# Moving the probability blocks of an attention kernel through DRAM: two stores and four loads in place of 16 transfers

**Profiler page.** How to read it: one execution, slowest core, us unless ns; L and a number is a source line. 1 busy time by engine, 2 the same in 40 slices (tenths; PEclk the granted TensorE clock), 3 DMA queues, 4 the chain that set the end, 5 groups by cost and what they waited for, 6 DMA issues and landing times.

```text
span 828.1 us, 15838 instructions
## 1 busy us (share of the span) xinstructions
PE 820.7 (99%) x4730; PEld 721.5 (87%) x4730; DVE 449.4 (54%) x761; ACT 446.7 (54%) x1301; POOL 536.9 (65%) x556
## 2 busy tenths in 40 slices
PE   8999999999999999999999999999999999999998
PEld 7888888988899888988889888998889888898887
DVE  6976544355634656245553555346562455626683
ACT  6856564464726555364644647356553546437632
POOL 1587777467875768756685578757687567865440
PEclk9999999999999999999999999999999999999999
DMA  9403322122211323123231222113230232311102
GB/s 312 136 17 101 112 80 67 55 92 67 94 36 59 98 68 97 25 70 97 75 96 54 90 68 92 38 54 97 69 97 25 70 97 68 107 42 46 47 18 89
DMA packets 50917, 64.59 MB, mean 78 GB/s; under 512 B 10864, under 2 KB 36848, under 8 KB 49872
## 3 DMA queue, kind: packets, MB, share of 16 engines
q1 hardware_dynamic: 50608, 63.81, 25.0%
q10 hardware_dynamic: 288, 0.52, 0.2%
HBM read 44.37 MB, written 4.19 MB: 59 GB/s over the span
## 4 chain that ended last, share of the span: by engine, by line
PE 89%; ACT 4%; SPq 3%; DMA 2%; DVE 2%; issue 1%; ACTq 0%; DVEq 0%
PE w_ps L1235 41%; PE o_ps L1235 35%; PE s_ps L1271 6%; PE s_ps L1277 6%; SPq L352 2%; ACT p_blocks L671 2%; ACT p_blocks L622 1%; DMA wo_raw<-ctx_dram 1%; DMA pT<-p_blocks 1%; PE w_ps L1292 0%; ACT kT L622 0%; PE s_ps L1235 0%; PE w_ps L1334 0%; DVE stats L935 0%; DVE p L1026 0%
## 5 line engine op out<-in xcount | busy, mean ns | idle before, releaser
L550 POOL TENSOR_SCALAR picked<-codes 128x256 f32<-128x256 int32 x112 | 126.3, 1128 | 19.2 <-POOL level L553 15.6
L515 POOL TENSOR_TENSOR p<-pos_raw,mask_add 128x1024 f32<-128x1024 f32 x32 | 69.9, 2185 | 104.5 <-ACT p_blocks L671 104.0
L671 ACT ACTIVATE p_blocks<-p,neg_max 128x128 f32<-128x128 f32 x248 | 96.1, 389 | 51.6 <-DVE neg_max L1028 43.0
L553 POOL TENSOR_TENSOR level<-level,picked 128x256 f32<-128x256 f32 x112 | 88.7, 792 | 20.8 <-POOL picked L550 20.8
L487 POOL TENSOR_TENSOR ring_lo<-k_raw,ring_hi 128x256 fp32r<-128x256 f32 x105 | 76.5, 741 | 27.4 <-ACT ring_hi L622 24.5
L622 ACT ACTIVATE ring_hi<-k_raw 128x256 fp32r<-128x256 f32 x105 | 38.7, 412 | 103.0 <-POOL k_raw L477 103.0
L1051 DVE TENSOR_TENSOR resid<-o_ps,resid 128x512 f32<-128x512 f32 x102 | 68.6, 685 | 43.3 <-PE o_ps L1235 43.1
L1235 PE MATMUL w_ps<-ctx_hi,ring_hi 128*128 128x512 f32 x210 | 84.7, 403 | 0.5 <-ACT kT L622 0.5
L1235 PE MATMUL w_ps<-ctx_hi,ring_lo 128*128 128x512 f32 x210 | 82.0, 391 | 0.0
L1235 PE MATMUL w_ps<-ctx_lo,ring_hi 128*128 128x512 f32 x210 | 81.7, 389 | 0.0
L622 ACT ACTIVATE p_blocks<-p_blocks,row_scale 128x128 f32<-128x128 f32 x248 | 77.0, 390 | 0.0
(11 more groups left out here) (235 smaller groups left out, 2295.2 us busy)
## 6 DMA issues: line engine op xcount, KB each, us to landing
pT<-p_blocks SPq DMA_DIRECT2D x480, 32.0 KB, 1.8
wv_raw<-wv_dram SPq DMA_DIRECT2D x8, 1024.0 KB, 4.8
q_raw<-q_dram SPq DMA_DIRECT2D x32, 256.0 KB, 3.3
wo_raw<-wo_dram SPq DMA_DIRECT2D x32, 256.0 KB, 3.9
k_raw<-k_dram SPq DMA_DIRECT2D x15, 512.0 KB, 3.5
resid<-x_dram SPq DMA_DIRECT2D x2, 1024.0 KB, 10.9
pos_raw<-pos_dram SPq DMA_DIRECT2D x32, 64.0 KB, 3.8
out_dram<-resid SPq DMA_DIRECT2D x7, 256.0 KB, 2.0
```

What stands on the lines that cost most here:

```text
L515: pool.tensor_tensor(p[:, :, :], pos, mask_add[:, :, :], ALU.add).then_inc(bias_done, 1)
L550: then(pool.tensor_scalar((level if code == 0 else picked)[:, :], codes[:, :], float(code), NF4[code], match, ALU.mult))
L553: then(pool.tensor_tensor(level[:, :], level[:, :], picked[:, :], ALU.add))
L671: e = act.activation(out(b), p[:, b, :].rearrange("p (k c) -> p k c", c=Q), ACT.Exp, bias=neg_max[:, b:b + 1], accum_out=prob_sum[:, b:b + 1])
```

**Starting point.**

| what | us |
|---|---|
| time, median of 3 runs (lowest, highest) | 829.47 (828.86, 829.69) |
| the profiled execution, its own time | 830.24 |
| the profiled execution, span of the trace | 828.1 |
| TensorE matmul busy | 820.7 |
| GpSimd, VectorE, ScalarE busy | 536.9, 449.4, 446.7 |
| TensorE busy in the stretch 256.70 to 354.00 (97.30) | 97.30 |
| 480 issues of `pT<-p_blocks`, median from issue to landing | 1.8 |

**Task.**

```python
x = rmsnorm(hidden_states, ln_weight)
h_q = (x @ w_q.T).reshape(b, lq, H, DH)
h_k = (key_value_states @ w_k.T).reshape(b, lk, H, DH)
h_v = (key_value_states @ w_v.T).reshape(b, lk, H, DH)
score = jnp.einsum('bqhd,bkhd->bhqk', h_q, h_k) + position_bias[None]
score = jnp.where(m, score, -jnp.inf)
score = jnp.where(m, softmax(score), 0.0)
attn = jnp.einsum('bhqk,bkhd->bqhd', score, h_v).reshape(b, lq, H * DH)
out = hidden_states + attn @ w_out.T
```

**Change tried.** From head 1 on, the turned blocks are stored in a DRAM scratch tensor, one store of 256 KB for each of VectorE's two turns; after the store, four loads of 128 KB bring them to `pT`. ScalarE's exponentials wait for the two stores in place of the transfers into `pT`. Head 0 is turned by TensorE as before, and the semaphore counts are adapted. `NQ` is 4.

```diff
+STORE = 16
+LOADS = 16 * NQ
...
+    blocks_d = nc.dram_tensor("blocks_dram", (2, P, 2, B, Q), f32, kind="Internal").ap()
...
+        blocks_stored = [sem(f"blocks_stored{i}") for i in range(2)]
...
-            def move_blocks(keys):
-                for k in keys:
-                    for i in range(NQ):
-                        sp.dma_start(pT[Q * k:Q * (k + 1), i, :, :],
-                                     p_blocks[Q * i:Q * (i + 1), k, :, :]).then_inc(pT_loaded, 16)
+            def move(h):
+                for pair in range(2):
+                    sp.wait_ge(p_turned_done, 2 * h + pair + 1)
+                    if pair == 0:
+                        sp.sem_inc(sp_passed, 1)
+                        sp.wait_ge(pT_loaded, LOADS * h)
+                    sp.dma_start(blocks_d[pair], p_blocks[:, 2 * pair:2 * pair + 2, :, :]).then_inc(blocks_stored[pair], STORE)
+                sp.wait_ge(attn_done, 2 * h)
+                sp.sem_inc(sp_passed, 1)
+                for pair in range(2):
+                    sp.wait_ge(blocks_stored[pair], STORE * (h + 1))
+                    for k in range(2):
+                        at = 2 * pair + k
+                        sp.dma_start(pT[Q * at:Q * (at + 1), :, :, :],
+                                     blocks_d[pair, :, k, :, :].rearrange("(i r) b c -> r i b c", i=NQ)).then_inc(pT_loaded, 16)
...
                     if not final:
-                        sp.wait_ge(p_turned_done, 2 * h + 1)
-                        sp.sem_inc(sp_passed, 1)
-                        sp.wait_ge(attn_done, 2 * h)
-                        move_blocks((0, 1))
-                        sp.wait_ge(p_turned_done, 2 * h + 2)
-                        move_blocks((2, 3))
+                        move(h)
...
-                if hf == 0 and out is by_blocks and not (isinstance(h, int) and h == 0):
-                    act.wait_ge(pT_loaded, 16 * NQ * NQ * h)
+                if hf == 0 and out is by_blocks:
+                    for pair in range(2):
+                        act.wait_ge(blocks_stored[pair], STORE * h)
...
-                pe.wait_ge(pT_loaded, 16 * NQ * NQ * h)
+                pe.wait_ge(pT_loaded, LOADS * h)
```

More of the change, by code:

```diff
@@ L398, in _ @@
             sp.wait_ge(ctx_lo_done, SPLITS)
+            for pair in range(2):
+                sp.sem_inc(blocks_stored[pair], STORE)
             def group(g, last):
@@ L879, in even_head @@
                     copy_values(g + 1, 3, r, loop_banks)
+            act.wait_ge(pT_loaded, LOADS)
             with act.Fori(0, GROUPS - 1) as g:
@@ L893, in _ @@
                 split_wo(i, PAIRS, last_wo_hi)
-            act.wait_ge(pT_loaded, 16 * NQ * NQ * (H - 1))
+            for pair in range(2):
+                act.wait_ge(blocks_stored[pair], STORE * (H - 1))
             for hf in range(2):
@@ L1130, in _ @@
                 dve.tensor_copy(pT[:, :, hf * HB:(hf + 1) * HB, :],
-                                s_ps[hf][:, :, :].rearrange("p b (i c) -> p i b c", c=Q)).then_inc(pT_loaded, 8 * NQ * NQ)
+                                s_ps[hf][:, :, :].rearrange("p b (i c) -> p i b c", c=Q)).then_inc(pT_loaded, LOADS // 2)
             dve.sem_inc(p_turned_done, 2)
@@ L1383, in _ @@
             pe.wait_ge(ctx_lo_done, SPLITS)
-            pe.wait_ge(pT_loaded, 16 * NQ * NQ)
+            pe.wait_ge(pT_loaded, LOADS)
             def odd_head(g, j, last):
@@ L1488, in _ @@
                 output(b, wo_hi, wo_lo)
-            pe.wait_ge(pT_loaded, 16 * NQ * NQ * (H - 1))
+            pe.wait_ge(pT_loaded, LOADS * (H - 1))
             for hf in range(2):
```

**Forecast.** The prediction took TensorE to set the time; three pauses of 0.2 + 0.9 + 0.4 = 1.5 us, counted as 1.9 with delayed matmuls beside them, would go, giving 827.6 us, range 826.8 to 829.0.

**Outcome.** About level: a run takes 0.21% less time than it did.

The changed kernel takes 827.93 us (median of 20 runs, 827.68 to 828.75), the kernel before 829.75 us in the same comparison (20 runs, 828.69 to 830.96). The ratio is 0.9979, with a 95% interval of 0.9973 to 0.9986: 1.2 to 2.2 us faster. The profiled execution took 828.08 us and its span is 826.2 us.

A forecast was written before the change was run, and what follows sets the result against it.

The forecast's parts named there:

- TensorE sets the time and only three pauses can be given back: TensorE, busy without a break in middle groups, regains only pauses of 0.2 and 0.9 us (first group), 0.4 us (last group).
- The sum: All three TensorE pauses go: 0.2 + 0.9 + 0.4 = 1.5 us; with delayed matmuls beside them, 1.9 us.
- Fewer issues bring the blocks sooner: On SyncE, ten of sixteen issues per head go and a DRAM trip is added; six of some 0.5 us remain.
- The last load lands about 8 us after the turn: In each changed head, the last of four loads lands about 8 us after the turn, instead of 12 to 14.
- the 12 to 14 us that I set against it: Landing time after the turn claimed for the last of the old kernel's sixteen transfers per head.
- the 2.0 and 2.9 taken from other transfers: DRAM trip: two stores land about 2.0 us after their issue, the loads about 2.9 us after theirs.
- the 0.5 us an issue that I took: SyncE's time for each of six issues per head, some 0.5 us, estimated from other transfers.
- ScalarE, waiting for the stores alone, comes free still earlier: Before its exponentials ScalarE waits only for the two stores, so it comes free before the last load's 8 us.
- Slower, if the trip through DRAM takes 15 us: Stores and loads hinder each other or weight loads; TensorE waits about 1 us in some 30 heads: about 858 us; chance 0.05.

**Why the prediction was right.**

The main cause: in the old kernel SyncE issued the sixteen transfers of a head in a chain of 0.63 us a piece, and in three heads of four the last one landed only 0.3 to 1.8 us before ScalarE's next exponentials, which had to wait for it. In the first pass of the loop and in the last group single issues took up to 1.3 us longer than the usual 0.59, and single landings up to 1.7 us longer than the usual 1.8. That used up the spare time; ScalarE's exponentials began late, and TensorE paused for what they feed. In the last group the steps fit together: an issue took 0.89 us longer where about 0.5 us was spare, ScalarE waited 2.22 us in place of the changed kernel's 1.74, and TensorE lost 0.48. Through DRAM the last load lands about 6 us after the first issue in place of 11.3, some 7 us before TensorE wants it. Slow issues of 1.45 and 1.82 us occurred in the changed kernel too, in the first pass and in the last group, and no engine waited for the blocks. That gave 1.66 us in the first pass and 0.48 us in the last group.

- *TensorE sets the time and only three pauses can be given back.* Right. Between fixed points of TensorE's program the first pass went from 102.55 to 100.89 us, the stretch with the last group from 611.96 to 611.48 us, and the middle groups kept a busy share of 580.00 in 580.00 us. The median fell by 1.82 us, from 829.75 to 827.93.
- *The sum: 1.5 us by the waits, 1.9 with the slowed matmuls beside them.* Right in size. The list of waits understates a pause: the waits of 0.2 and 0.9 us in the first pass stand for 1.66 us between the starts of the same matmuls. The two stretches add to 2.14 us, and the span fell by 1.9, because that execution also began 0.23 us later at the first fixed point. The match with the median, which fell by 1.82, is partly luck: the pauses were counted in a single execution, which at 830.24 us was slower than the median of its kernel, and in a second trace of that kernel one of the three was absent and another was split in two.
- *Fewer issues bring the blocks sooner, because ten issues of 0.63 us fall away.* Right in its effect, too narrow in its reason. With sixteen loads out of DRAM, 18 issues a head, the kernel took 828.18 us, within the spread of four loads. There each issue comes every 0.455 us, and the last load landed 0.7 us sooner than the old transfers, with ScalarE waiting for the stores alone; in that trace this was enough. What counts is when the last transfer lands; the number of issues is only one way to it. That lateness is what costs was shown from the other side: four more transfers a head in the old kernel made it 864.8 us.
- *The last load lands about 8 us after the turn.* Too high: 6.3 us after the first store's issue in a middle head. The old transfers took 11.3 us there; the 12 to 14 us that I set against it hold for the first pass and the last group, with 11.6 to 13.7. The stores landed in 2.2 us and the loads in 2.6, close to the 2.0 and 2.9 taken from other transfers; the two stores took 0.81 us and the four loads 1.74, less than the 0.5 us an issue that I took.
- *ScalarE, waiting for the stores alone, comes free still earlier.* True, and worth nothing with four loads. With ScalarE bound to the loads again the kernel took 828.13 us and no engine waited for the blocks.
- *Slower, if the trip through DRAM takes 15 us, so that TensorE waits in every head.* Did not come. DRAM took 15.7 MB more of writes and of reads, and TensorE has not one wait for a load of blocks. Nor would it have cost something in each of some 30 heads: in every fourth head the old transfers had 22 us to spare.

Why the incidents fall where they do is less firm. In the two traces of the old kernel nine issues of block transfers took over 0.62 us, from 0.88 to 1.89, and each has a 16 KB packet of the instruction queue that begins within 0.4 us of its start; the two slow issues of the changed kernel have one too. All of them lie in the first pass or in the last group. From 160 to 740 us there is no such packet, nor any issue of a block transfer over 0.61 us. The packet beside the issue of 1.89 us, in the old kernel's DMA queues from 112.9 to 115.2 us (packets, MB, share):

```profile
q8 instruction: 1, 0.02, 3.8%
```

The Trainium skill (Runtime: NRT & Kernel Launch, section Instruction fetch mechanics) says that a sequencer's instruction store is refilled in blocks of 16 KiB by its own DMA queue, and that crossing a block is mostly hidden. The size agrees with the trace; here an issue beside such a packet took 0.3 to 1.3 us longer than its neighbours of 0.59. No run shows for which engine a packet was, nor was the code's size changed, so that the refill causes the slow issue is argued and not shown.

**What to carry to other kernels.**

When an engine that is busy for 99% has a few short pauses, ask how much spare time the transfer behind them has in every pass: here the hidden transfers landed 0.3 to 1.8 us early in three heads of four, so they cost nothing in six groups of eight and 0.5 to 1.7 us where something delayed one, and four more issues a head cost 35 us. A mean of the spare time misleads: it would have been 1.35 us, but of a delay of 0.89 us in one head TensorE paid 0.48, because only about 0.5 us was spare there. Ten issues a head, 0.63 us each, were saved for 30 heads and brought 1.8 us, because they were hidden; count only what reaches the busy engine. To size a pause, compare the starts of two fixed instructions in both traces, since the waits alone showed 1.1 of 1.66 us.

**What the runs showed that I had not expected.**

- An issue's time on SyncE doesn't follow the bytes of a transfer. A 32 KB transfer from SBUF to SBUF held SyncE for 0.59 us, 32 KB from DRAM to SBUF for 0.42, 128 KB from DRAM for 0.43, and a 256 KB store for 0.34. To landing they took 1.8, 1.7, 2.6 and 2.2 us. Whether the two memories or the shapes make the difference isn't shown.
- The old kernel's times spread over 2.3 us (828.69 to 830.96 in 20 runs) and the changed kernel's over 1.1 us. That fits incidents that vary from run to run and are now absorbed; the two traces of the old kernel show them in different sizes.
